# Sampling with 128 contraction rows, zero-padded projected rows in a ring, and results that pass through DRAM

### Which function is being tuned?

```python
x = x + dynamic_conv(_gn(x))          # L0: a 3x3 convolution whose weights depend on the image
x = x + _L1_conv_ref(_gn(x), ...)     # L1, below; x is (32, 64, 56, 56), float32

om = lax.conv_general_dilated(x, w_off, (1, 1), [(1, 1), (1, 1)], dimension_numbers=dn) + b_off
dy, dx, m = (om[:, :9], om[:, 9:18], jax.nn.sigmoid(om[:, 18:]))
py = dy + row + ky                    # 9 taps, one sampling point for each tap and pixel
px = dx + column + kx
sampled = jax.vmap(_bilinear)(x, py, px) * m[:, None]
y = jnp.einsum('nckhw,ock->nohw', sampled, w.reshape(Cout, C, 9)) + b
y = (y - mean) * lax.rsqrt(var + 1e-05) * gamma + beta      # mean, var over images and pixels
return jax.nn.relu(y)
```

### Which lines change?

- `z` no longer holds the whole image. It is a ring of 5 parts of 7 rows and a copy of 4 rows behind them, with an all-zero part between two pairs. Its 128 partitions are (image, block, column) as before, but each of the four (image, block) groups has its own quarter of the columns, and the rest of that quarter is zero.
- ScalarE copies a projected part to `zs` in the order in which it lies in PSUM, and the DMA queue of SyncE spreads it to the four places in `z` (8 transfers instead of 4 when the halo copy is needed).
- A sampling matmul contracts over all 128 partitions, and the zeros keep the images and blocks apart: 28 pixels of one row times 4 groups x 8 channels x 5 rows (160 columns, 5 candidate rows instead of 6). Four image rows go to four strips of 32 output partitions. A band has 6 units of 12 such products (4 rows, 3 taps) in slots 0, 1, 2, 4, 5 and 6, instead of 8 half units of 16 or 20.
- `weigh` takes 480 elements on 128 partitions 6 times a band (432 on 120, 8 times), `total` takes 1440 elements twice (864, 4 times). The offsets are turned in 2 matmuls of 128x108 instead of 8 of 64x54.
- A pair's result goes to `ysb` and from there to DRAM; 14 pairs come back near the end, and x1 comes back in three parts. `last_mem` is gone.
- The products `spread` stay at the head of their slots, as before; offsets are taken in slot 5 instead of 4 on VectorE.
- The branch for large offsets is adapted to the new layouts.

```diff
-RPS = BAND // 2
+QROWS, LANE = 4, 32
+QUADS = BAND // QROWS
 PX2 = 2 * W
 BLK = W // 2
 BC = 32
 XOFF = (0, W - BC)
 GPX = BAND * BLK
-PXB = 2 * BLK
-PXP = 64 + PXB
+LPX = BAND * LANE
+QPX = QROWS * LANE
 TAPS = 9
...
-SPAN = 6
+SPAN = 5
+TROW = 3
+UNITS = 3
...
-ZROWS, ZPAD = H + 6, 3
 ZG = 7
+ZSLOTS = 5
+ZHALO = 4
+ZROWS = ZSLOTS * ZG + ZHALO
...
-YCH = 4
+YCH = 2
 FQ = 2
 FG = PAIRS // FQ
-YRP = (H // 2) // YCH
+KEPT = PAIRS - FQ
+X1_SPLIT = (6, 12)
+YRP = (H // QROWS) // YCH
+YROWS = H // YCH
+YN = YROWS * W // YRP * YCH
...
+SAMPLE_AT = {0: 0, 1: 1, 2: 2, 4: 3, 5: 4, 6: 5}
 SPREAD_AT = {1: 0, 2: 1, 3: 2, 4: 3, 7: 4}
 DIST_AT = {1: 0, 2: 1, 3: 2, 4: 3, 7: 4}
...
+def z_part(q, j):
+
+    return (ZGROUPS + 1) * q + 1 + j
+
+
+def z_row(q, row):
+
+    return ZG * (z_part(q, row // ZG) % ZSLOTS) + row % ZG
+
+
+def z_writes(m):
+
+    return 2 if m % ZSLOTS == 0 else 1
+
+
+def z_landed(m, odd):
+
+    return 64 * sum(z_writes(n) for n in range(1, m + 1) if n % 2 == odd)
+
+
+def z_last_step(m):
+
+    q, j = divmod(m, ZGROUPS + 1)
+    return BANDS * q + (0 if j == 0 else min(BANDS - 1, (ZG * (j - 1) + ZG + 2) // BAND))
...
-        z = sb("z", [128, TAPS, OWN, ZROWS])
+        zs = sb("zs", [128, 2, ZG * KO])
+        zero = sb("zero", [128, ZG * KO])
+        z = sb("z", [128, 4, ZROWS, KO])
...
+            def spread_blocks(m, part):
+                at = ZG * (m % ZSLOTS)
+                if m >= ZSLOTS:
+                    sp.wait_ge(s["v_pe"], UNITS * QUADS * (z_last_step(m - ZSLOTS) + 1))
+                for i in range(2):
+                    for blk in range(2):
+                        lo = 64 * i + 32 * blk
+                        for to, rows in ((at, ZG), (ZSLOTS * ZG, ZHALO))[0:z_writes(m)]:
+                            sp.dma_start(z[lo:lo + 32, 2 * blk + i, to:to + rows, :].rearrange("p r m -> p (r m)"),
+                                         part[lo:lo + 32, 0:rows * KO]).then_inc(z_ld[m % 2], 16)
+
+            def projected(q, j):
+                n = ZGROUPS * q + j
+                sp.wait_ge(s["z_a"], n + 1)
+                if n == 0:
+                    sp.wait_ge(s["zeroed_p"], 4)
+                spread_blocks(z_part(q, j), zs[:, n % 2, :])
+                if j == ZGROUPS - 1:
+                    spread_blocks(z_part(q, ZGROUPS), zero[:, :])
...
+                if b == 2 and is_pair(q - 1) and q - 1 < KEPT:
+                    sp.wait_ge(s["ysb_a"], 2 * q)
+                    sp.dma_start(y_d[q - 1], ysb[:, (q - 1) % FQ, :]).then_inc(s["y_st"], 16)
...
+                fresh = [] if g1 is None else list(z_groups(g1))
+                if fresh:
+                    projected(g1 // BANDS, fresh[0])
...
+                for j in fresh[1:]:
+                    projected(g1 // BANDS, j)
...
             def turn_offsets(g):
                 pe.wait_ge(s["om_v"], g + 1)
-                for rp in range(RPS):
-                    for blk in range(2):
-                        last = mm(Ob[64 * blk:64 * blk + 64, 64 * rp:64 * rp + 64].rearrange("p (i m) -> p i m", i=2)[:, :, 0:CH],
-                                  om[:, PXB * rp:PXB * rp + 64], offsets_of(blk), start=True, stop=True)
+                for quad in range(QUADS):
+                    last = mm(turned_to(quad)[:, :, :, 0:CH],
+                              om[:, QROWS * quad:QROWS * quad + QROWS, :].rearrange("p r w -> p (r w)"),
+                              ident[:, :].rearrange("p (i b m) -> p b i m", i=2, b=2)[:, :, :, 0:CH], start=True, stop=True)
                 last.then_inc(s["pt_pe"], 1)
...
-            def sample(q, b, rp, half):
+            def sample(q, b, unit):
                 g = BANDS * q + b
-                n = 2 * (RPS * g + rp)
-                if rp + half == 0:
+                n = UNITS * QUADS * g + unit
+                quad, t = divmod(unit, UNITS)
+                if unit == 0:
                     pe.wait_ge(s["xw_a"], len(TAP_PAIRS) * (g + 1))
-                    pe.wait_ge(s["z_a"], ZGROUPS * q + z_need(b))
-                if n + half == 0:
+                    there = z_part(q, z_need(b) - (b < BANDS - 1))
+                    for odd in range(2):
+                        pe.wait_ge(z_ld[odd], z_landed(there, odd))
+                if n == 0:
                     pe.wait_ge(s["sig_a"], 12)
                     pe.wait_ge(s["zeroed"], 4)
-                if n + half == 2:
+                if n == 2:
                     pe.wait_ge(s["res_v"], 2 * BANDS)
-                if half == 0 and n >= 4:
-                    pe.wait_ge(s["prod_v"], n - 2)
-                for k in range(*HALVES[half]):
-                    row = BAND * b + 2 * rp + tap(k)[0] - 2 + ZPAD
-                    for i in range(2):
-                        for blk in range(2):
-                            at = 64 * i + 32 * blk
-                            dst = Vs[(n + i) % 4][64 * blk:64 * blk + PXB, 0:TAPS * SPAN * OWN]
-                            last = mm(dst.rearrange("p (o k r) -> p o k r", o=OWN, k=TAPS)[:, :, k, :],
-                                      xw[at:at + BC, g % 2, k, PXB * rp:PXB * rp + PXB],
-                                      z[at:at + BC, k, :, row:row + SPAN], start=True, stop=True)
-                        if k == TAPS - 1:
-                            last.then_inc(s["v_pe"], 1)
+                if n >= 4:
+                    pe.wait_ge(s["prod_v"], n - 3)
+                for k in range(TROW):
+                    for j in range(QROWS):
+                        r = QROWS * quad + j
+                        row = z_row(q, BAND * b + r + t - 1 - 2)
+                        dst = Vs[n % 4][LANE * j:LANE * j + BLK, 0:4 * OWN * TROW * SPAN]
+                        m = TROW * t + k
+                        last = mm(dst.rearrange("p (g o k r) -> p g o k r", g=4, o=OWN, k=TROW)[:, :, :, k, :],
+                                  xw[:, g % 2, m, BLK * r:BLK * r + BLK],
+                                  z[:, :, row:row + SPAN, OWN * m:OWN * m + OWN].rearrange("p g r o -> p g o r"),
+                                  start=True, stop=True)
+                last.then_inc(s["v_pe"], 1)
...
             def projected(q, j):
                 n = ZGROUPS * q + j
                 act.wait_ge(s["z_pe"], n + 1)
-                if n == 0:
-                    act.wait_ge(s["zeroed_p"], 4)
-                if q:
-                    act.wait_ge(s["v_pe"], 2 * RPS * (BANDS * (q - 1) + min(BANDS - 1, (ZG * j + ZG + 2) // BAND) + 1))
-                at = ZPAD + ZG * j
-                f(z[:, :, :, at:at + ZG].rearrange("p k o r -> p (k o) r"),
-                  Zp[:, 0:ZG * KO].rearrange("p (r m) -> p m r", r=ZG), ACT.Copy,
-                  scale=1.0 / WSCALE2).then_inc(s["z_a"], 1)
+                if n >= 2:
+                    m = z_part(*divmod(n - 2, ZGROUPS))
+                    act.wait_ge(z_ld[m % 2], z_landed(m, m % 2))
+                f(zs[:, n % 2, :], Zp[:, 0:ZG * KO], ACT.Copy, scale=1.0 / WSCALE2).then_inc(s["z_a"], 1)
...
             def result(q):
                 act.wait_ge(s["yt_pe"], q + 1)
+                if q >= FQ:
+                    act.wait_ge(s["y_st"], 16 * min(q, KEPT))
+                    act.wait_ge(s["sty_v"], q - 1)
                 for blk in range(2):
-                    f(result_to(y_all[:, q, :], blk), result_from(blk), ACT.Identity, bias=bias_t[:, :]).then_inc(s["ysb_a"], 1)
+                    f(result_to(ysb[:, q % FQ, :], blk), result_from(blk), ACT.Identity, bias=bias_t[:, :]).then_inc(s["ysb_a"], 1)
...
-            def weigh(q, b, rp, i):
+            def weigh(q, b, unit):
                 g = BANDS * q + b
-                n = RPS * g + rp
-                u = 2 * n + i
-                if i == 0:
-                    if rp == 0:
-                        dve.wait_ge(s["wy_p"], g + 1)
-                    if n >= 2:
-                        dve.wait_ge(s["y_v"], n - 1)
-                m = TAPS * SPAN
+                u = UNITS * QUADS * g + unit
+                quad, t = divmod(unit, UNITS)
+                n = QUADS * g + quad
+                if unit == 0:
+                    dve.wait_ge(s["wy_p"], g + 1)
+                if t == 0 and n >= 2:
+                    dve.wait_ge(s["y_v"], n - 1)
+                m = TROW * SPAN
                 dve.wait_ge(s["v_pe"], u + 1)
-                v.tensor_tensor(prod[:, n % 2, i, :, :], Vs[u % 4][0:PXP, 0:m * OWN].rearrange("p (o m) -> p o m", o=OWN),
-                                wy[:, g % 2, 2 * rp + i, :, :].rearrange("p k r -> p (k r)").unsqueeze(1)
-                                .broadcast_to([PXP, OWN, m]), ALU.mult).then_inc(s["prod_v"], 1)
-
-            def total(q, b, rp):
-                n = RPS * (BANDS * q + b) + rp
-                dve.wait_ge(s["prod_v"], 2 * n + 2)
-                if q >= 2 and b == 0 and rp == 0:
+                v.tensor_tensor(prod[:, n % 2, :, m * t:m * t + m].rearrange("p (g o) m -> p g o m", g=4),
```

(156 more changed lines are left out.)

137 lines of the change are left out of this document (67 added, 70 removed).

### What does the profiler show before the change?

How to read it: one execution, slowest core, us unless ns; L and a number is a source line. 1 busy time by engine, 2 the same in 40 slices (tenths; PEclk the granted TensorE clock), 3 DMA queues, 4 the chain that set the end, 5 groups by cost and what they waited for, 6 DMA issues and landing times.

```text
span 1767.8 us, 111665 instructions; the slowest of 8 cores (1737.0 to 1767.8 us)
## 1 busy us (share of the span) xinstructions
PE 1576.0 (89%) x50342; PEld 1123.0 (64%) x50342; DVE 1476.7 (84%) x2635; ACT 1262.8 (71%) x2168; POOL 801.7 (45%) x713
## 2 busy tenths in 40 slices
PE   3779989999998999999898999999999899998873
PEld 2446667666666766666666766667666666666652
DVE  5548888898889898998888888898998888888765
ACT  4377767777777777787777777777777778667643
POOL 6264445445444444554454454445545445434320
PEclk9879999999999999999899999999999999999885
DMA  5133232322323232232323223232322322221132
GB/s 162 41 98 96 65 91 67 100 60 74 92 62 99 65 105 55 75 102 65 90 67 104 54 77 95 66 100 67 104 62 82 87 68 68 71 56 55 43 77 89
DMA packets 113399, 139.40 MB, mean 79 GB/s; under 512 B 27345, under 2 KB 101521, under 8 KB 110869
## 3 DMA queue, kind: packets, MB, share of 16 engines
q1 hardware_dynamic: 112917, 132.19, 27.1%
HBM read 30.27 MB, written 44.96 MB: 43 GB/s over the span
## 4 chain that ended last, share of the span: by engine, by line
PE 77%; issue 10%; DVE 6%; ACT 5%; POOL 1%; DMA 1%; DVEq 0%; POOLq 0%; ACTq 0%
PE Vs L586 29%; PE Cv L494 16%; PE Ob L525 12%; PE Db L563 8%; PE Zp L540 4%; PE Ob L551 3%; PE Cv L467 2%; DVE prod L1032 2%; ACT dist L790 1%; ACT bsp L740 1%; PE Cv L456 1%; POOL oh L1264 1%; DVE st L895 1%; ACT asp L734 1%; PE Vs L494 1%
## 5 line engine op out<-in xcount | busy, mean ns | idle before, releaser
L586 PE MATMUL Vs<-z,xw 32*56 32x48 f32 x32256 | 648.5, 217 | 69.4 <-issue 62.3
L586 PEld LDWEIGHTS Vs<-z,xw 32*56 32x56 f32 x32256 | 527.1, 130 | 266.8 <-issue 216.0
L1032 DVE TENSOR_TENSOR prod<-Vs,wy 120x432 f32<-120x432 f32 x896 | 508.0, 597 | 120.1 <-PE Vs L586 119.1
L1041 DVE TENSOR_REDUCE yp<-prod 120x16 f32<-120x864 f32 x448 | 470.9, 1051 | 11.6
L790 ACT ACTIVATE dist<-Db 128x448 f32<-128x448 f32 (+1 forms) x560 | 281.3, 502 | 220.8 <-PE Db L563 218.7
L494 PE MATMUL Cv<-asp,dw 128*64 128x448 f16 x2520 | 353.5, 372 | 16.7 <-DVE xa L968 4.2
L798 ACT ACTIVATE xw<-dist 128x448 f32<-128x448 f32 (+1 forms) x560 | 302.5, 540 | 17.8
L1254 POOL TENSOR_TENSOR bsp<-xn,bsp 64x896 f16<-64x896 f32 x128 | 232.9, 1820 | 161.5 <-ACT bsp L740 159.0
L1243 POOL TENSOR_TENSOR asp<-xn,asp 64x784 f16<-64x784 f32 x128 | 207.8, 1624 | 140.2 <-ACT asp L734 134.2
L1274 POOL TENSOR_TENSOR wy<-rel 120x432 f32<-120x432 f32 x112 | 101.8, 909 | 372.3 <-DVE rel L1019 199.8
L525 PE MATMUL Ob<-bsp,woff 128*32 128x224 f16 x5376 | 229.3, 268 | 21.4 <-issue 21.1
(11 more groups left out here) (137 smaller groups left out, 1607.7 us busy)
## 6 DMA issues: line engine op xcount, KB each, us to landing
bwin<-bsp SPq DMA_DIRECT2D x448, 66.0 KB, 2.1
awin<-asp SPq DMA_DIRECT2D x448, 58.0 KB, 2.2
xa<-in_x SPq DMA_DIRECT2D x16, 1568.0 KB, 7.6
x<-xn SPq DMA_DIRECT2D x64, 392.0 KB, 3.7
offsets<-om SPq DMA_DIRECT2D x112, 112.0 KB
x_own<-xa SPq DMA_DIRECT2D x128, 24.5 KB
xa<-x_own SPq DMA_DIRECT2D x4, 784.0 KB, 11.5
out<-last_mem SPq DMA_DIRECT2D x8, 392.0 KB, 4.1
```

What stands on the lines that cost most here:

```text
L586: last = mm(dst.rearrange("p (o k r) -> p o k r", o=OWN, k=TAPS)[:, :, k, :], xw[at:at + BC, g % 2, k, PXB * rp:PXB * rp + PXB], z[at:at + ...
L1032: v.tensor_tensor(prod[:, n % 2, i, :, :], Vs[u % 4][0:PXP, 0:m * OWN].rearrange("p (o m) -> p o m", o=OWN), wy[:, g % 2, 2 * rp + i, :, : ...
L1041: v.tensor_reduce(yp[:, q % 2, RPS * b + rp, :, :], prod[:, n % 2, :, :, :], AX.X, ALU.add)\
```

### How long did it take before?

| what | value |
|---|---|
| time, median of 3 runs | 1765.18 us (1757.27 to 1765.72) |
| the profiled execution's own time | 1769.61 us |
| its span on the slowest core | 1767.8 us (the 8 cores: 1737.0 to 1767.8) |
| TensorE matmuls busy | 1576.0 us (89%), 50342 instructions |
| TensorE weight loads busy | 1123.0 us (64%), 50342 instructions |
| VectorE busy | 1476.7 us (84%) |
| ScalarE busy | 1262.8 us (71%) |
| GpSimd busy | 801.7 us (45%) |
| chain that ended last | PE 77%, issue 10%, DVE 6%, ACT 5%, POOL 1%, DMA 1% |
| mean granted TensorE clock, slowest core | 0.953 |

### What was predicted before the run?

The prediction took TensorE to bound the kernel where the change acts. From 1765 us it added 95 for sampling and took off 22 for turning and shape changes, 30 for issue gaps and 20 for waits: 1788 us, range 1700 to 1870.

### Did it help?

Change in run time: +29.1%.

The changed kernel takes 2278.39 us (median; 2276.48 to 2312.05) against 1765.45 us for the kernel before, run beside it: 1.291 times the time, with a 95% interval of 1.286 to 1.297, or 513 us more. It is slower, far outside the range of 1700 to 1870 us.

A forecast was written before the change was run, and what follows sets the result against it.

The forecast's parts named there:

- TensorE bounds the kernel, VectorE's savings lie off the path: Where the change acts, TensorE hardly waits for VectorE, so VectorE's shorter products and sums, about 1.8 us a band, don't count.
- A slot takes 24 x 160 columns x 0.218 ns = 0.84 us and 0.11 for its entry: Sampling products on TensorE: six slots take 5.7 us a band against 4.84 before, adding 95 us over 112 bands.
- Moving rows at a step of 72 numbers may go slower, at a cost of hundreds of microseconds: Opposite risk for TensorE's moving operand: stepped reads slower than contiguous ones, costing hundreds of microseconds; no chance of its own.
- Fewer turning products and changes of shape give back 22 us: TensorE's work besides sampling: fewer turning products and changes of shape save about 22 us.
- The idle time for issue shrinks by a third with the number of instructions, 30 us: TensorE's issue gaps, about 90 us over the span, lose a third, 30 us, as its instructions fall by a third.
- Fewer waits for VectorE and a shorter last band give about 20 us: Waits for VectorE and the last band: together they save about 20 us.
- The transfers to the ring stay hidden: Transfers to the ring have several microseconds between projection and use, and should stay hidden.
- The sum of 1788 us: Whole kernel: 1765 + 95 - 22 - 30 - 20 = 1788 us.
- the direction forecast, slower: Whole kernel: chance of slower 0.51, of the same 0.13, of faster 0.36.

### Why was the prediction wrong?

The main cause: the change lays the projected image out row by row, but the sampling product still takes its columns with the row as the fastest index, so that neighbouring float32 columns of the moving operand lie 288 bytes apart. TensorE then streams at about half its rate. With the columns taken in the order in which they lie in memory, and the results in the same places of PSUM, the changed kernel took 1749 us instead of 2278, and a slot of 24 sampling instructions held TensorE 0.95 us instead of 1.86. With the results laid out in the order of the read too it took 1753 us. The row-by-row layout put alone into the kernel before made that one 7.2% slower. The Trainium skill says it in "Advanced Engine Details and Errata", section "SBUF Cachelines": lines of 16 bytes, full speed for accesses that stay in a line, at least two hits on a line needed, a penalty when each access goes to another one. The runs agree: in the kernel before, with nothing changed but the layout, a slot of 40 instructions took 0.69 us with neighbours 8 bytes apart, 1.02 with 16 bytes and 1.02 with 288 bytes, against 0.66 with contiguous ones.

Point by point:

- *TensorE bounds the kernel, VectorE's savings lie off the path.* Right. The two sampling operations of VectorE fell from 979 to 809 us busy, and its idle time before `weigh` rose from 120 to 652 us. (The saving was 1.5 us a band, where 1.8 was reckoned.)
- *A slot takes 24 x 160 columns x 0.218 ns = 0.84 us and 0.11 for its entry.* This is the step that failed. The price of a column was taken as twice that of a contiguous float16 product in four strips. It holds for a contiguous float32 operand (35 ns an instruction measured, 34.9 forecast), but in the change that operand isn't contiguous, and an instruction took 73 ns. (The 0.42 ns given for a float16 column in one strip is 0.44 by the row that it was read from, 0.39 us for 16 products of 224 columns in four strips; the factor of two stays.) Six slots took 10.96 us a band instead of 5.7, which is 5.26 us x 112 = 589 us over the forecast; with the columns in order they took 5.47.
- *Moving rows at a step of 72 numbers may go slower, at a cost of hundreds of microseconds.* Named, and it is what happened, but it was left out of the sum, the range and the chances, because no row showed such a read. A step that sits in the innermost index of the diff, at the costliest instruction of the kernel, should have had a chance of its own and a range that reaches it: at twice the streaming time, 0.84 x 6 x 112 = 564 us on top of the forecast.
- *Fewer turning products and changes of shape give back 22 us.* The turning products gave nothing back: there are a quarter as many, and they were busy 77.8 us instead of 73.9. The other work of TensorE did fall, by 44 us, but more than half of that in the first and the offset convolution (29 us), whose products are the same. Why they took less isn't shown; the granted clock was higher (0.985 on the slowest core, against 0.953).
- *The idle time for issue shrinks by a third with the number of instructions, 30 us.* The size was off, and the reason isn't the only one. Idle time in which TensorE waited for nothing that the profile shows fell from 98.3 us to 5.1 in the changed kernel, but it fell to 25.9 too in the kernel before with the row-by-row layout, which has exactly as many instructions (50342). The gaps close when the products take longer; fewer instructions aren't needed. With the columns in order and a third fewer instructions it fell to 37.6 us, by 61. What TensorE waits for in these gaps isn't shown.
- *Fewer waits for VectorE and a shorter last band give about 20 us.* Somewhat less, by what the traces show. TensorE's waits for VectorE fell from 47.1 to 42.3 us, and its idle time in the last 60 us of the span from 37.5 to 28.0; the two overlap in part.
- *The transfers to the ring stay hidden.* Nearly so in the changed kernel, where TensorE waited 7.7 us for them. With the columns in order it waited 34.1 us, 17 times, the longest 5.2, so there this step would have missed by as much. Bands are shorter there, and the transfers come out of one queue that also waits for VectorE's offsets (207.8 us) and for ScalarE's copies (62.1 us); which of these delays them isn't shown.
- *The sum of 1788 us.* With the read in order, the rest of the change takes 1.4% less time than the kernel before (0.9864 times), about 1741 us for a kernel before of 1765. The sampling products then cost 54 us more (648.5 to 702.7), the other work of TensorE 36 us less, and its idle time is 34 us less (61 less for issue, 34 more for the transfers to the ring): 16 us less in all, the difference of the spans. So the direction forecast, slower, came true through a cost that the sum didn't hold, which is luck; without it the sum would have pointed the wrong way, though the range would have held.

### What carries over to other kernels?

When a diff moves a layout, write down for each TensorE operand how many bytes lie between neighbouring columns in the order in which the instruction takes them, before counting columns and instructions: with float32 here, 8 bytes were nearly as good as contiguous and 16 bytes were as bad as 288. The loop order of the columns is free as long as the result is taken out in the same order, so choose it by the read, and let the permutation fall on the write to PSUM or on VectorE's read, which cost nothing here. And a price taken from one kind of operand (type, order, strips) is only a price for that kind; a risk that the rows can't price still belongs in the range.

### What did the runs show of the hardware?

- A float32 moving operand whose columns each lie in another 16 bytes streams at about half rate. In tiles of 32 rows a 48-column instruction went from 13.75 to 23.75 ns (four at a time, 288 bytes), in strips of 32 columns with 128 rows a 160-column one from 35 to 73 ns (288 bytes). Over all sampling products of the kernel before the busy time was 648.5 us with the columns 4 bytes apart, 655.8 with 8, 903.6 with 16 and 899.8 with 288.
- Writing the columns to PSUM 15 floats apart changed nothing: 0.95 us a slot with and without. The Trainium skill, in "Advanced Engine Details and Errata", section "PSUM Cachelines", says that any access pattern that isn't contiguous slows matmuls down much; for these float32 products, with the read in order, the measurement decides that it doesn't.
- Four column strips with 128 rows, float32, 160 columns each, run together: 35 ns an instruction is a quarter of what one strip would take by an estimate from this kernel's own float32 price (160 x 0.86 = 138 ns; 0.86 ns a column from two products with 288 and 2 columns that took 453 and 208 ns).
- VectorE's product of 128x480 float32 read the PSUM bank transposed (neighbouring elements 8 floats apart) in the same time as in order (655 against 654 ns).
